# Waiting for the last expert that a rank's picks have, with the counts read ahead of the block loop

## The chip, the cores and the metric

The kernel runs on one core of one Trainium2 chip. The metric is device time in microseconds of one execution, as the median of several runs. The engines are named as the profile names them: PE (TensorE, matrix products; PEld is its weight load), DVE (VectorE), ACT (ScalarE), POOL (GpSimd) and SP (SyncE, which here issues most of the DMA transfers). A trailing q, as in SPq, means the engine's sequencer, which waits, reads registers and issues transfers.

## The reference

2048 tokens (8 sequences of 256) with 256 values each go through two layers, each an attention and a feed-forward part with a layer norm ahead of each and the input added behind. The part that matters here is the last: a mixture of 32 experts. Every token picks four experts, and its result is the weighted sum of what they give, plus a shared expert:

```python
logits = flat @ router_w.T
scores = jnp.sqrt(jax.nn.softplus(logits))
_, idx = jax.lax.top_k(scores + expert_bias, K)          # K = 4 of E = 32
topv = jnp.take_along_axis(scores, idx, axis=1)
topv = topv / (topv.sum(axis=-1, keepdims=True) + 1e-20)
probs = jnp.zeros((T, E), flat.dtype).at[jnp.arange(T)[:, None], idx].set(topv)
# for each expert: acc + p[:, None] * (silu(clip(x @ wg.T)) * clip(x @ wu.T)) @ wd.T
```

## The kernel before

Attention, the first feed-forward part and the shared expert come first; the change touches what lies behind them, and a little of what leads up to it.

**Picks and places.** DVE finds a token's four experts and sorts them by number, highest first. `pick` (tokens x 16 tiles x 4 ranks x 32 experts) holds ones and zeros: rank 0 is the pick with the highest expert number, rank 3 that with the lowest. From counts by expert follows each token's row in `rows_by_expert`, a list in DRAM sorted by expert; `find_slots` works out the places batch by batch (five batches), and POOL scatters the rows (line 891). After the last batch, `count_blocks` on DVE counts each expert's rows and the blocks of 128 rows that they fill; `upto[e]` is the number of blocks through expert e. PE spreads some of these values over all partitions (`spread`, line 1518), and `place_blocks` writes the tables that the loop reads: a block's first row (`start_i`), its expert, the number of trips, and `stored_i` (lines 1926 and 1930).

**The block loop.** Blocks are worked on in order of expert, as a pipeline over the engines. SP loads a block's 128 rows into one of four buffers `xb` (line 733). PE turns the rows (line 1614), multiplies with the gate and up weights (1625), turns the hidden rows (1632) and multiplies with the down weights (1636). ACT copies and takes tanh, DVE clips, multiplies, and reads each row's tag, which says where the result goes (2157 to 2169). POOL stores each block's 128 results to `results_by_rank` in DRAM (line 927), a list by rank and token. `y_stored[q]` counts the landed stores of the blocks with number q modulo 4. The steps are issued four blocks to a trip. On SP, loads 0 to 7 stand ahead of its loop; from block 4 on, a load waits until the tag of the block before it in the same buffer has been read (`dest_read`). The loop `sp.Fori(2, trips)` begins with block 8; each of its trips reads four first rows with one read, then issues four loads. On PE, the loop's entry likewise stands behind the turning of block 8; ACT enters its loop at block 8 as well.

**Gathering by rank.** Results of rank k lie in rows k x 2048 to (k+1) x 2048. When SP has issued the last block's load it reads, for rank 3, 2 and 1 in turn, four values of `stored_i` (line 745: a load from memory into a register and a check of its range), waits for `y_stored` of all four residues (line 748), and issues two loads of 1 MB each for that rank (line 597). The values give the blocks through a fixed expert: a token's lowest pick can be expert 28 at most, the next 29, the next 30, since the others lie above. Rank 0 waits for all stores, and is loaded in four parts of 512 KB. DVE (even tiles) and PE (odd tiles, as a product with a diagonal matrix) multiply each rank's rows with their weights and add them up, and SP writes the output in eight parts (lines 758 and 760).

**What sets the order.** Every engine's order is written out by hand; each runs its list in order, and semaphores hold it where it needs another's work. SP's transfers leave in the order in which they stand in its list.

Of the kernel before, what the change touches and what calls it, by code (L numbers as in the profile page):

```python
# [8 lines left out]
ALU = mybir.AluOpType  # L9
ACT = mybir.ActivationFunctionType  # L10
AX = mybir.AxisListType
F32 = mybir.dt.float32
# [4 lines left out]
P = 128  # L17
SEQS, SEQ, D = 8, 256, 256
TOKENS = SEQS * SEQ
# [205 lines left out]
def two_block_kernel(nc, x_in, wqkv0, wproj, bproj, wffn, debias, wdown, center, slope,  # L225
                     wqkv1, bq1, bk1, bv1, router, ebias, wexp_in, out):
    ctx = ExitStack()
    with ctx:
# [174 lines left out]
        start_i = sb("start_i", [1, BLOCKS], I32)  # L403

        trips_i = sb("trips_i", [1, 2], I32)
        stored_i = sb("stored_i", [1, 2 * (TOPK - 1) * 4], I32)
        spread_w = cut(arena, SPLITS_AT, TOPK * len(PE_TILES) * P, "p (k i q) -> p k i q", k=TOPK, i=len(PE_TILES))
        yg = cut(arena, ONE_AT, TOPK * TILES * D, "p (k t d) -> p k t d", k=TOPK, t=TILES)
# [208 lines left out]
        def _(sp):  # L617
# [98 lines left out]
            sp.wait_ge(divided[1], SEQS * QT)  # L716
            load_experts(16, 22)
            load_experts(25, 27)
            sp.wait_ge(values_made, 1)
            load_experts(30, EXPERTS)  # L720
            trips = block_trips(sp)
            sp.wait_ge(scattered, TILES * TOPK * 16)
# [12 lines left out]
            starts = starts_of(0, 8)  # L735
            for b in range(8):
                load_block(starts[b], b, b % 4, b >= 4)
            with sp.Fori(2, trips) as i:
                starts = starts_of(4 * i, 4)
                for j in range(4):  # L740
                    load_block(starts[j], 4 * i + j, j, True)
            sp.wait_ge(blocks_ready, 2)
            for n, k in enumerate(range(TOPK - 1, 0, -1)):
                at = (TOPK - 1 + n) * 4
                stored = [sp.value_load(stored_i[0:1, at + q:at + q + 1], min_val=(n + 1) * TOKENS // P * 4,
                                        max_val=BLOCKS * 4) for q in range(4)]
                for q in range(4):
                    sp.wait_ge(y_stored[q], stored[q])
                for half in range(2):
                    load_results(sp, k, half * TILES // 2, TILES // 2, rank_gathered[k - 1][half])  # L750
            for q in range(4):
# [466 lines left out]
        def _(pe):  # L1218
# [288 lines left out]
            def count():  # L1507
# [3 lines left out]
                                    start=(t == 0), stop=(t == TILES - 1))  # L1511
                ins.then_inc(counts_ready, 1)

            def spread():

                pe.wait_ge(values_made, 1)
                for i in range(4):
                    ins = pe.matmul(bank[6][:, i * P:i * P + BLOCKS], vec[:, i:i + 1].broadcast_to([P, P]),
                                    ident[:, 0:BLOCKS], start=True, stop=True)
                ins.then_inc(spread_ready, 1)  # L1520
# [25 lines left out]
            def attention(n):  # L1546
# [38 lines left out]
                if n:  # L1585
                    shared_up(1)
                    shared_up(2)
                    turn_rows(SEQS - 1)
                    logits(len(BATCHES) - 1)
                    ranks(len(BATCHES) - 2)  # L1590
                    shared_down(1)
                    shared_up(3)
                    ranks(len(BATCHES) - 1)
                    count()
                    shared_down(2)
                    spread()
                    shared_down(3)

            front()
            attention(0)  # L1600
# [89 lines left out]
        def _(dve):  # L1690
# [221 lines left out]
            def place_blocks():  # L1912
                dve.wait_ge(spread_ready, 1)
                starts, owners, froms, ends = (bank[6][:, i * P:i * P + BLOCKS] for i in range(4))
                dve.tensor_copy(start_i[:, :], starts[0:1, :])
                dve.tensor_copy(eb_i[:, :], owners[0:1, :])
                dve.tensor_scalar(tagb, owners, TAG, None, ALU.mult)
                then(dve.tensor_scalar(valid, froms, iota_p[:, 0:1], None, ALU.is_le))
                then(dve.scalar_tensor_tensor(out=valid, in0=ends, scalar=iota_p[:, 0:1], in1=valid,
                                              op0=ALU.is_gt, op1=ALU.mult))  # L1920
                then(dve.scalar_tensor_tensor(out=pad, in0=valid, scalar=0.0, in1=trash, op0=ALU.is_equal, op1=ALU.mult))
                then(dve.tensor_scalar(trips_i[:, 0:1], upto[0:1, EXPERTS - 1:EXPERTS], float(3 - 4 * FEWEST), None, ALU.add))
                dve.tensor_scalar(trips_i[:, 1:2], trips_i[:, 0:1], 2, None, ALU.logical_shift_right).then_inc(blocks_ready, 1)
                lowest = EXPERTS - TOPK
                n, by_block = (TOPK - 1) * 4, [1, TOPK - 1, 4]
                then(dve.scalar_tensor_tensor(out=stored_i[:, 0:n].rearrange("p (k q) -> p k q", q=4),
                                              in0=upto[0:1, lowest:EXPERTS - 1].unsqueeze(2).broadcast_to(by_block), scalar=3.0,
                                              in1=iota32[0:1, 0:4].unsqueeze(1).broadcast_to(by_block),
                                              op0=ALU.add, op1=ALU.subtract))
                dve.tensor_scalar(stored_i[:, n:], stored_i[:, 0:n], 2, 4, ALU.logical_shift_right,  # L1930
                                  ALU.logical_shift_left).then_inc(blocks_ready, 1)
# [122 lines left out]
            def attention(n):  # L2054
# [27 lines left out]
                if n:  # L2082
# [7 lines left out]
                    top_four(len(BATCHES) - 1)  # L2090
                    pick_four(len(BATCHES) - 1)
                    shared_clip(2)
                    find_slots(len(BATCHES) - 1)
                    shared_hidden(2)

# [183 lines left out]
```

## Time and profile before

| what | us |
|---|---|
| median of 3 runs | 630.58 |
| lowest and highest of them | 630.38, 634.15 |
| the profiled execution's own time | 627.01 |
| its span in the trace | 625.2 |
| PE busy (share of the span) | 548.4 (88%) |
| DVE, ACT, POOL busy | 431.9, 352.1, 243.0 |

The page lists the busy time of each engine; the chain of waits follows the last instruction back to what released it, step by step, so that its shares say on which engine the time went. A time in the trace counts from the span's start. The block loop runs from about 450 to 603 us, the gathering from 594 us to the end.

### The profile page before, as it was taken

To read this page: it belongs to the slowest core of one execution; us is meant where nothing else is said; L and a number is where in the kernel's file an instruction comes from. 1 tells how busy PE (TensorE), PEld (TensorE's weight loads), DVE (VectorE), ACT (ScalarE), POOL (GpSimd) and SP (SyncE) were. 2 spreads that over 40 slices of the span, in tenths; PEclk is the share of its full clock that TensorE was granted. 3 is DMA by queue.
4 is the path that set the end of the run, shared out by engine and by line. 5 is a ranking of instruction groups with operands and counts; after the bars stand their busy time and mean duration, and the time that the engine had idled before them with its cause. 6 is when DMAs were issued, how large, how long until landed. Compare 5 with 4: busy or idle time off the path is not lost.

```text
span 625.2 us, 14150 instructions
## 1 busy us (share of the span) xinstructions
PE 548.4 (88%) x4202; PEld 394.0 (63%) x4203; DVE 431.9 (69%) x1296; ACT 352.1 (56%) x902; POOL 243.0 (39%) x341
## 2 busy tenths in 40 slices
PE   3999898999979899899898988787499999999986
PEld 2565555665458764576666765455378787788864
DVE  4558887788047886677788683557367787777755
ACT  2553566776726578357664656443146565666662
POOL 2352100000243213266544545467525555555530
PEclk9999999999899799999998988698989999999999
DMA  8599807000680005777305262155434444445499
GB/s 257 172 305 284 251 20 194 3 3 3 203 208 1 2 0 167 213 232 252 130 13 204 77 229 71 52 192 190 150 102 150 151 149 141 153 152 152 144 377 345
DMA packets 49536, 95.21 MB, mean 152 GB/s; under 512 B 8580, under 2 KB 40524, under 8 KB 46924
## 3 DMA queue, kind: packets, MB, share of 16 engines
q1 hardware_dynamic: 41804, 75.34, 39.2%
q0 software_dynamic: 7680, 19.21, 8.2%
q8 instruction: 29, 0.48, 0.3%
q14 instruction: 23, 0.19, 0.1%
HBM read 58.54 MB, written 35.59 MB: 151 GB/s over the span
## 4 chain that ended last, share of the span: by engine, by line
PE 57%; DVE 19%; DMA 7%; ACT 6%; issue 5%; POOL 5%; DVEq 0%; SPq 0%; ACTq 0%; POOLq 0%
PE banks L1625 10%; PE banks L1424 6%; PE banks L1636 6%; PE banks L1380 5%; PE banks L1241 4%; DVE mx L1944 4%; PE banks L1445 4%; POOL rows_by_expert L891 4%; DVE mx L1941 3%; PE banks L1614 3%; PE banks L1316 3%; PE banks L1247 2%; DMA arena<-negT 2%; DMA arena<-results_by_rank 2%; PE banks L1451 2%
## 5 line engine op out<-in xcount | busy, mean ns | idle before, releaser
L1096 ACT ACTIVATE arena<-banks 128x512 f32<-128x512 f32 (+1 forms) x256 | 129.6, 549 | 81.0 <-PE banks L1424 44.2
L927 POOL DMA_INDIRECT results_by_rank<-attn_w,goes x80 | 77.9, 974 | 77.1 <-ACT attn_w L1174 35.8
L1424 PE MATMUL banks<-arena 98*128 98x256 bf16 (+1 forms) x512 | 88.7, 268 | 15.3 <-ACT arena L1096 5.2
L1380 PE MATMUL banks<-arena 96*128 96x256 bf16 (+1 forms) x512 | 81.3, 263 | 5.1 <-DVE mx L1941 2.5
L1941 DVE TENSOR_REDUCE mx<-banks 128x4 f32<-128x1024 f32 x64 | 75.9, 1220 | 14.3 <-PE banks L1380 14.3
L1625 PE MATMUL banks<-arena,attn_w 128*128 x320 | 84.1, 386 | 0.4 <-issue 0.3
L891 POOL DMA_INDIRECT rows_by_expert<-arena,bpb x64 | 63.9, 998 | 51.6 <-ACT arena L1096 29.3
L1424 PEld LDWEIGHTS banks<-arena 98*128 98x128 bf16 x512 | 43.6, 101 | 48.0 <-ACT arena L1096 18.5
L1944 DVE TENSOR_REDUCE mx<-banks 128x4 f32<-128x1024 f32 (+1 forms) x48 | 57.6, 1222 | 19.0 <-PE banks L1384 18.9
L1380 PEld LDWEIGHTS banks<-arena 96*128 96x128 bf16 x512 | 49.7, 98 | 20.4 <-issue 5.6
L1625 PEld LDWEIGHTS banks<-arena,attn_w 128*128 128x128 f32 x320 | 55.7, 194 | 5.5 <-issue 1.1
L2138 DVE TENSOR_SCALAR attn_w<-banks 128x256 f32<-128x256 f32 x80 | 34.0, 425 | 31.4 <-PE banks L1625 26.8
L1636 PE MATMUL banks<-arena,attn_w 128*128 x160 | 49.8, 393 | 5.0 <-issue 3.1
L1168 ACT ACTIVATE attn_w<-attn_w 128x128 f32<-128x128 f32 x80 | 24.8, 310 | 51.1 <-DVE attn_w L2138 51.1
L812 POOL DMA_DIRECT2D arena<-negT x24 | 12.1, 509 | 98.3 <-ACT negT L1028 98.3
L1384 PE MATMUL banks<-mask_s,identb 128*128 128x128 bf16 x256 | 41.0, 223 | 0.0
L1636 PEld LDWEIGHTS banks<-arena,attn_w 128*128 128x128 f32 x160 | 28.6, 190 | 16.3 <-issue 13.2
L1614 PE MATMUL banks<-ident,pvs 128*128 128x128 f32 x160 | 31.3, 279 | 7.5 <-DMA pvs<-rows_by_expert 7.5
L1445 PE MATMUL banks<-arena 128*17 128x256 f32 x512 | 34.6, 388 | 1.1 <-ACT pvs L1037 1.1
L899 POOL TENSOR_SCALAR_AFFINE_SELECT arena<-arena 128x256 f32<-128x256 f32 x64 | 26.1, 418 | 22.1 <-ACT arena L1096 22.0
L1163 ACT ACTIVATE attn_w<-banks 128x256 f32<-128x256 f32 x80 | 30.1, 376 | 7.8 <-PE banks L1614 7.7
L804 POOL TENSOR_TENSOR arena<-arena 128x512 bf16<-128x512 f32 x16 | 18.2, 1158 | 40.2 <-ACT arena L939 40.2
(246 smaller groups left out, 1103.7 us busy)
## 6 DMA issues: line engine op xcount, KB each, us to landing
arena<-parts_dram SPq DMA_DIRECT2D x72, 256.0 KB, 4.1
pvs<-rows_by_expert SPq DMA_DIRECT2D x80, 130.0 KB
parts_dram<-arena SPq DMA_DIRECT2D x24, 384.0 KB, 3.5
arena<-results_by_rank SPq DMA_DIRECT2D x6, 1024.0 KB, 9.7
arena<-in SPq DMA_DIRECT2D x2, 2304.0 KB
rows_by_expert<-zero SPq DMA_DIRECT2D x1, 4160.0 KB, 24.1
arena<-in SPq DMA_DIRECT2D x2, 1920.0 KB
arena<-in SPq DMA_DIRECT2D x3, 768.0 KB
```

The costliest lines, as they stand in the source:

```text
L891: pool.indirect_dma_start(xs, bass.IndirectOffsetOnAxis(ap=slot[:, t, k:k + 1], axis=0), xn4[:, t, :], None).then_inc(scattered, 16)
L927: pool.indirect_dma_start(ys, bass.IndirectOffsetOnAxis(ap=goes[:, j:j + 1], axis=0), yb[j], None).then_inc(y_stored[j], 16)
L1096: act.activation(p_ring[n][:, i % P_RING, :], st_bank[RING_AT[n]["s", b, s] % 3][:, 0:P_WIDTH[n]], ACT.Exp, scale=HD ** -0.5).then_inc(exp ...
L1380: ins = pe.matmul(dst[:, a * nk:(a + 1) * nk], q_rows(n, slice(0, STACK), h0 + a, b, qt * P, P), k_rows(n, slice(0, STACK), h0 + a, b, 0, ...
L1384: ins = pe.matmul(dst[:, a * nk + nk - P:(a + 1) * nk], identb[:, :], mask_s[:, :], start=False, stop=True)
L1424: ins = pe.matmul(dst[:, at:at + SEQ - q0], keys, q_rows(n, slice(0, ROWS), s, b, q0, SEQ - q0), start=True, stop=(n == 0 or b < POOL_MASKS))
L1445: ins = pe.matmul(pv_bank[rows, col:col + SEQ], vals, p[:, kt * SEQ:(kt + 1) * SEQ], start=(kt == 0), stop=(kt == QT - 1))
L1614: ins = pe.transpose(bank[p][:, k * P:(k + 1) * P], xb[:, q, k * P:(k + 1) * P], ident[:, :])
L1625: ins = pe.matmul(bank[2 + p][:, 0:2 * INNER], xbT[:, p, k, :], experts[:, bass.ds(e * EW + k * 2 * INNER, 2 * INNER)], start=(k == 0), st ...
L1636: pe.matmul(bank[6 + p][:, 0:D], hidT[:, p, :], experts[:, bass.ds(e * EW + 2 * KD * INNER, D)], start=True, stop=True).then_inc(y_ready, 1)
L1941: ins = dve.tensor_reduce(out, src.rearrange("p (q h k) -> p q h k", q=QT, k=nk), AX.X, ALU.max)
L1944: ins = dve.tensor_reduce(out, src.rearrange("p (h k) -> p h k", k=nk), AX.X, ALU.max)
```

## The change

PE sums, for ranks 1 to 3, over all partitions whether a token there picked expert e with that rank. For this, DVE takes a maximum over the 16 tiles of `pick` (ranks 1 to 3, 3 x 32 values a partition) into `has_pick`, ahead of `find_slots` of the last batch, and PE multiplies it with ones, behind the shared expert's last part. DVE then takes, where the sum is over zero, the expert's `upto`, and the maximum of these for each rank: the blocks through the last expert that this rank's picks have. `stored_i` is made from these three values in place of those of the fixed experts 28 to 30; as rank 1 now stands first in it and rank 3 last, SP reads the places in that order.

On SP, the wait for `stored_i` and the reads of all twelve values move from behind the loop to between the load of block 7 and the loop; the waits on `y_stored` and the loads by rank stay behind it. The semaphore `values_made` is now raised by the new reduction as well, so those that waited for 1 wait for 2.

```diff
+        has_pick = sb("has_pick", [P, (TOPK - 1) * EXPERTS], F32)
+        upto_last = sb("upto_last", [1, TOPK - 1], F32)
...
-            sp.wait_ge(values_made, 1)
+            sp.wait_ge(values_made, 2)
             load_experts(30, EXPERTS)
             trips = block_trips(sp)
             sp.wait_ge(scattered, TILES * TOPK * 16)
...
             starts = starts_of(0, 8)
             for b in range(8):
                 load_block(starts[b], b, b % 4, b >= 4)
+            sp.wait_ge(blocks_ready, 2)
+            stored = [[sp.value_load(stored_i[0:1, at + q:at + q + 1], min_val=n * TOKENS // P * 4, max_val=BLOCKS * 4)
+                       for q in range(4)] for n, at in ((n, (TOPK - 1 + TOPK - 1 - n) * 4) for n in range(1, TOPK))]
             with sp.Fori(2, trips) as i:
                 starts = starts_of(4 * i, 4)
                 for j in range(4):
                     load_block(starts[j], 4 * i + j, j, True)
-            sp.wait_ge(blocks_ready, 2)
             for n, k in enumerate(range(TOPK - 1, 0, -1)):
-                at = (TOPK - 1 + n) * 4
-                stored = [sp.value_load(stored_i[0:1, at + q:at + q + 1], min_val=(n + 1) * TOKENS // P * 4,
-                                        max_val=BLOCKS * 4) for q in range(4)]
                 for q in range(4):
-                    sp.wait_ge(y_stored[q], stored[q])
+                    sp.wait_ge(y_stored[q], stored[n][q])
                 for half in range(2):
                     load_results(sp, k, half * TILES // 2, TILES // 2, rank_gathered[k - 1][half])
...
+            def last_picks():
+
+                pe.matmul(bank[5][:, 2 * P:2 * P + (TOPK - 1) * EXPERTS], ones[:, :], has_pick[:, :], start=True, stop=True
+                          ).then_inc(spread_ready, 1)
+
             def spread():
 
-                pe.wait_ge(values_made, 1)
+                pe.wait_ge(values_made, 2)
...
                     shared_down(3)
+                    last_picks()
...
-                lowest = EXPERTS - TOPK
                 n, by_block = (TOPK - 1) * 4, [1, TOPK - 1, 4]
+                by_expert = [1, TOPK - 1, EXPERTS]
+                each = has_pick[0:1, :].rearrange("p (k e) -> p k e", e=EXPERTS)
+                dve.wait_ge(spread_ready, 2)
+                then(dve.scalar_tensor_tensor(out=each, in0=bank[5][0:1, 2 * P:2 * P + (TOPK - 1) * EXPERTS].rearrange(
+                                                  "p (k e) -> p k e", e=EXPERTS), scalar=0.0,
+                                              in1=upto[0:1, :].unsqueeze(1).broadcast_to(by_expert),
+                                              op0=ALU.is_gt, op1=ALU.mult))
+                then(dve.tensor_reduce(upto_last[:, :], each, AX.X, ALU.max))
                 then(dve.scalar_tensor_tensor(out=stored_i[:, 0:n].rearrange("p (k q) -> p k q", q=4),
-                                              in0=upto[0:1, lowest:EXPERTS - 1].unsqueeze(2).broadcast_to(by_block), scalar=3.0,
+                                              in0=upto_last[:, :].unsqueeze(2).broadcast_to(by_block), scalar=3.0,
...
                     shared_clip(2)
+                    dve.tensor_reduce(has_pick[:, :].rearrange("p (k e) -> p k e", e=EXPERTS),
+                                      pick[:, :, 1:TOPK, :].rearrange("p t k e -> p k e t"), AX.X, ALU.max
+                                      ).then_inc(values_made, 1)
                     find_slots(len(BATCHES) - 1)
```

## Rows read from the trace of the kernel before

**Rows 1.** The page's chain that ended last, shares of the span by engine.
```profile
PE 57%; DVE 19%; DMA 7%; ACT 6%; issue 5%; POOL 5%; DVEq 0%; SPq 0%; ACTq 0%; POOLq 0%
```

**Rows 2.** Window: us, busy of engines (x instructions), PEclk, DMA share, GB/s.
```profile
469.00:474.00 5.00, 5.00 (x28) 4.39 (x29) 3.43 (x19) 3.03 (x12) 2.69 (x3) 1.00 0.47 146
```

**Rows 3.** The chain in order of time, near the end: start, us, what.
```profile
594.92 6.73 DMA results_by_rank<-attn_w,goes
...
602.09 12.27 DMA arena<-results_by_rank
```

**Rows 4.** Window in the tail, columns as in rows 2.
```profile
596.00:598.00 2.00, 0.96 (x6) 0.52 (x4) 1.54 (x7) 0.77 (x3) 1.05 (x1) 1.00 0.97 401
```

**Rows 5.** The page's costliest groups: POOL's stores of results.
```profile
L927 POOL DMA_INDIRECT results_by_rank<-attn_w,goes x80 | 77.9, 974 | 77.1 <-ACT attn_w L1174 35.8
```

**Rows 6.** SP in order of time in the tail: start, us, line, what.
```profile
590.28 0.33 SPq L733 DMA_DIRECT2D pvs<-rows_by_expert  x1
...
594.13 0.81 SPq L597 DMA_DIRECT2D arena<-results_by_rank  x2
...
597.34 0.95 SPq L597 DMA_DIRECT2D arena<-results_by_rank  x2
...
601.73 0.81 SPq L597 DMA_DIRECT2D arena<-results_by_rank  x2
```

**Rows 7.** SP's waits, 590.4 to 602: total us, times, longest.
```profile
SPq L748 <- DMA results_by_rank<-attn_w,goes: 1.7, 2, 1.0
```

**Rows 8.** Groups by line and form, DVE: busy, mean ns, idle before.
```profile
L2005 DVE TENSOR_REDUCE products<-arena 128x128 bf16<-128x512 f32 x3 | 3.1, 1020 | 0.1
L2028 DVE TENSOR_REDUCE pk<-arena 128x16 f32<-128x512 f32 x3 | 2.1, 686 | 0.1
```

**Rows 9.** DVE in order of time around the last batch's slots.
```profile
432.03 0.22 DVE L2021 SCALAR_TENSOR_TENSOR arena<-iota,banks 128x64 f32<-128x64 f32 x1 [2.48 <-PE banks L1502]
...
433.20 0.17 DVE L2029 CAST bpb<-pk 128x8 uint32<-128x8 f32 x1
```

**Rows 10.** POOL in order of time: first scatter of the last batch.
```profile
438.90 0.96 POOL L891 DMA_INDIRECT rows_by_expert<-arena,bpb  x1 [0.30 <-issue]
```

**Rows 11.** Windows with half clock and a pause, columns as in rows 2.
```profile
211.70:219.30 7.60, 7.60 (x31) 6.88 (x32) 6.52 (x25) 4.34 (x10) 1.21 (x2) 0.55 0.01 3
...
434.80:437.70 2.90, 2.90 (x7) 2.36 (x8) 2.67 (x10) 0.63 (x1) 1.99 (x3) 0.50 0.25 92
...
446.50:453.40 6.90, 0.00 (x0) 0.00 (x0) 0.00 (x0) 0.51 (x1) 1.92 (x2) 0.86 0.31 98
453.50:458.20 4.70, 4.61 (x13) 3.38 (x14) 1.20 (x5) 1.35 (x4) 0.00 (x0) 0.50 0.20 53
```

**Rows 12.** SP's waits, 445 to 480, for the scattered rows.
```profile
SPq L725 <- DMA rows_by_expert<-arena,bpb: 5.1, 1, 5.1
```

**Rows 13.** SP in order of time: loads of block 7 and block 8.
```profile
462.75 0.33 SPq L733 DMA_DIRECT2D pvs<-rows_by_expert  x1
...
464.39 0.34 SPq L733 DMA_DIRECT2D pvs<-rows_by_expert  x1
```

**Rows 14.** SP's waits between those two loads (463.1 to 464.5).
```profile
SPq L733 <- DVE tag L2157: 0.6, 1, 0.6
```

**Rows 15.** Line 745's loads: duration ns min/median/max, first and last start.
```profile
L745 SPq TENSOR_LOAD <-stored_i x12: 261/269/455, 590.8 to 600.1; - x12
```

**Rows 16.** The chain at the loop's start: reading eight starts, first block's landing.
```profile
450.56 0.56 SPq L725
...
451.31 2.13 DMA pvs<-rows_by_expert
```

**Rows 17.** PE in order of time: block 8 turned, then the loop's entry.
```profile
466.93 0.38 PE L1614 MATMUL banks<-ident,pvs 128*128 128x128 f32 x2
...
468.99 0.69 PE L1636 MATMUL banks<-arena,attn_w 128*128 x2 [0.81 <-ACT attn_w L1180]
```

**Rows 18.** POOL in order of time: block 73's store.
```profile
591.64 0.96 POOL L927 DMA_INDIRECT results_by_rank<-attn_w,goes  x1 [0.78 <-DVE goes L2169]
```

## The prediction

> **What bounds the kernel now.** I read the page's chain first, then followed it through the last 180 us with windows, then SP's own timeline at the two places that the change touches. The chain's shares show a kernel bound by PE [rows 1], and inside the expert loop that is literal: in a stretch near the loop's start PE is busy all 5.00 of 5.00 us at full clock [rows 2]. So a time lost once by PE inside the loop is not given back later. The end is different. Block 75's store takes 6.73 us to land, a rank's load 12.27 us [rows 3], and the DMA share is 0.97 once these loads run [rows 4]: the tail is bound by transfers. There are 80 stores, so 80 blocks [rows 5].
>
> In the tail SP issues the last block's load at 590.28, rank 3 at 594.13, rank 2 at 597.34, rank 1 at 601.73 [rows 6]. Behind rank 3's issue (594.13 + 0.81 = 594.94) lie 2.40 us until rank 2's, and SP waited for nothing there: its waits at L748 are two, 1.7 us together, the longer 1.0 [rows 7]. Those 2.40 us are four reads and four waits. Rank 1's gap is 601.73 - 598.29 = 3.44, less a wait of 1.0 again 2.44; rank 3's is 594.13 - 590.61 = 3.52, less 0.7 it is 2.8, with the loop's exit in it.
>
> **Ahead of the blocks.** The change gives DVE a reduction of 1536 elements to 96. Reductions of 512 elements took 686 and 1020 ns; three times that is 2.1 to 3.1 us [rows 8]. It goes where DVE idles 2.48 us ahead of 432.03 [rows 9], so the last slots come 0 to 0.6 us late. They are ready at 433.37, and POOL takes up the last batch only at 438.90 [rows 9, 10]: hidden, with 5.5 us of cover. The one matmul over 96 columns comes behind the shared part, where PE does nothing from 446.5 to 453.4 [rows 11]; the two short DVE operations follow it, and SP then still waits for scatters (5.1 us at L725 [rows 12]). The second step on the semaphore for loading the last experts is passed before the first is today. All of this: nothing.
>
> **The reads ahead of the loop.** By the reference's own arithmetic on its default inputs, the blocks through expert 26, 28, 30 and 31 are 67, 74, 76 and 79 (80 after padding to fours, as in rows 5). Rank 3's last expert is 26, rank 2's is 28, rank 1's is 30; the fixed bounds were 28, 29 and 30. So the waits go from blocks 74, 75, 76 to 67, 74, 76. But SP issues in order, and comes to rank 3 only after the last block's load at 590.28. By then 67 blocks are long stored, so the lower count saves the wait of 0.7, and the reads that are now behind SP save the other 2.8: rank 3 starts about 3.1 us sooner (591.0 for 594.13).
>
> The price is at the loop's front. Twelve reads now stand between the load of block 7 (462.75) and that of block 8 (464.39) [rows 13]. SP waits only 0.6 us there for DVE's tags [rows 14]. Three times 2.40 is 7.2 with the twelve waits, which stay behind; I take 6.8 for the reads alone (ends: 12 x 0.27 = 3.2, were only the loads themselves to count [rows 15], and 3 x 2.8 = 8.4). I stay by 2.40, as it is the same four instructions with no wait in between. Block 8 is then issued 6.8 - 0.6 = 6.2 us late, at 470.6, and lands about 2.13 us later [rows 16], at 472.7. PE turned it at 466.93 [rows 17]: 5.8 us late. Behind the waiting SP stand blocks 9 to 11, behind PE's wait all of the loop. Back comes the 0.81 us that PE waits for ACT's entry into its loop ahead of 468.99 [rows 17], as ACT now enters during the stall. **Cost: 5.0 us.**
>
> PE then stands idle nearly 6 us, and this kernel shows what follows: after the 6.9 us without PE work up to 453.4 the granted clock is 0.50, the 1.2 GHz level, from 453.5 to 458.2 [rows 11]. PE is the bound, so half clock for 4.8 us loses **2.4 us**. Ends: 2.9 us at half clock after another pause (1.5), and 7.6 us at a mean of 0.55, of which 6.8 are at half (3.4) [rows 11]. I take the middle, as that pause is the nearest in length and has the same work behind it.
> The Trainium skill (TensorE: Matmul & The Clock Gate, "HAM oscillation — how this bites in real kernels") speaks against the change here: a matmul loop that stops for a DMA starts again at the throttled clock, and the extra time is half of the throttled time. Rows 11 agree; by the stall alone, without that rule, the sum would be 2.4 lower.
>
> **The tail.** Rank 3's 2 MB start 3.1 us sooner, into a DMA that is not full then. But block 73's store starts at 591.64 [rows 18], and rank 2 needs blocks through 73 (74 of them). Today it lands before the loads begin, by 594.13; once loads run, a store takes up to 6.73 [rows 3], so rank 2 can go at about 598.3, 1.0 later than today's 597.34. Rank 1 still needs block 75 and stays at 601.7. I take 3.1 - 1.0 = **2.1 us gained** (ends 0 and 3.1).
>
> **Sum:** 5.0 + 2.4 - 2.1 = +5.3. The profiled execution took 627.01 (span 625.2), so 632.3; the median of the three runs is 630.58, 3.6 above it, so 635.9. Ends: 5.0 + 1.5 - 3.1 = +3.4 and 6.6 + 3.4 - 0 = +10.0 (8.4 us of reads less 0.6, 0.4 and 0.8); if the reads cost 3.2, the clock does not fall and all of 3.1 is gained: -1.7.
>
> **Rivals.**
> *The reads are hidden, and the kernel is faster.* Place: SP between blocks 7 and 8. Cover there is 0.6 us of waiting, 0.4 between landing (464.39 + 2.13) and use, and 0.8 of ACT's entry. If twelve reads cost under 1.8 us, only the tail is left: -2.1, 628.5. It decides where a read costs about 0.33 us (12 x 0.33 = 3.9, less 1.8, meets the 2.1); above, it is slower. For it: eight block starts were read in 0.56 us [rows 16], and a load alone is 0.27. Against: those eight came in one load without a range check, while these twelve with theirs took 2.40 a rank in the trace. Chance 0.10.
> *The tail gives nothing.* If the order of transfers only changes while the DMA stays full, 3.1 us of head start are eaten by slower stores, which hold back the last blocks and with them rank 0: +7.4, 638.0. For it: share 0.97 [rows 4] and a store at 6.73. Against: the DMA has room before 594. Chance 0.20.
> The Trainium skill (DMA: Bandwidth & Descriptors, "Issuing engines are not separate DMA queues") has POOL's and SP's transfers interleave on the same 16 engines; by this rule alone the stores pay for loads that come sooner, which is this rival. Rows 3 and 6 agree so far as a store landed late once loads ran.
> *The clock stays low longer*, as in the 6.8 us: +6.3, 636.9. Chance 0.10.
> *The change does not do what it says*: the count comes out no lower for rank 3, which then waits for block 73 as today, so that only the reads move: +7.4, 638.0. Chance 0.05.
>
> **How the numbers follow.** The forecast has 0.55: 635.9, its own range 634 to 638. The range over the cases, 632.0 to 639.5, leaves out the hidden reads (0.10) and the far high end. A change under 1% (6.3 us) cannot be told from none here. Slower by more: most of the two cases at +7.4 (0.21), half of the low clock (0.06), the forecast's upper end (0.07): 0.34. Faster by more than 1% needs twice the tail's whole head start: 0.03. Within: 0.63.
>
> **What would show it.** Right: SP's load of block 8 some 7.8 us after that of block 7 instead of 1.64; PE idle near 5.8 us waiting for that transfer, then a granted clock of 0.50 for some 5 us; rank 3's load within 0.5 us of SP's last block load; rank 2's load no more than 1 us from where it stands now relative to that; the last output some 2 us closer to the last block load. Wrong: a gap of PE at block 8 under 2 us (reads cheap), the reads standing elsewhere in SP's order, DVE's reduction making POOL wait ahead of the last batch, or no half clock behind the stall.

## The result, and the profile after

The changed kernel takes 637.34 us (median of 10 runs, 633.23 to 641.21) against 630.48 (10 runs, 623.81 to 634.15). The ratio after to before is 1.0123, with a 95% interval of 1.0082 to 1.0163: slower by about 1.2%. The ratio leaves out slow runs, those more than 1.5% above the fastest of their kernel, so it is not quite that of the medians (1.0109). The profiled execution took 635.39 with a span of 633.6, against 627.01 and 625.2.

I cut both spans at two points that each kernel has: SP's first block load and its last.

| us | before | after | difference |
|---|---|---|---|
| span's start to the first block load | 451.31 | 452.51 | +1.2 |
| first block load to the last | 138.98 | 145.78 | +6.8 |
| of it, gap between the loads of blocks 7 and 8 | 1.65 | 7.78 | +6.1 |
| of it, from block 8's load to the last | 125.89 | 125.91 | 0.0 |
| last block load to the end of the span | 34.97 | 35.33 | +0.4 |

The first row is nothing that I can put down to the change. Over the twelve kernels of the experiments, most of which have the changed front, this point lies anywhere from 448.4 to 457.3, and the experiment that keeps the whole front and puts the reads back is not slower than the kernel before. The loss is in the second row, and the tail gave nothing. In the second row 0.65 us are left beside the gap: they lie ahead of block 7's load (12.09 us behind the first block load for 11.44). Two experiments with the same code up to there take 11.57 and 11.58, so I do not put them down to the reads.

SP in order of time, kernel after (start, duration, line, what): the loads of blocks 7, 8 and the last one, then the loads by rank. These answer to [rows 13] and [rows 6].

```profile
464.60 0.33 SPq L735 DMA_DIRECT2D pvs<-rows_by_expert  x1
472.38 0.34 SPq L735 DMA_DIRECT2D pvs<-rows_by_expert  x1
...
598.29 0.33 SPq L735 DMA_DIRECT2D pvs<-rows_by_expert  x1
598.98 0.85 SPq L599 DMA_DIRECT2D arena<-results_by_rank  x2
606.89 0.81 SPq L599 DMA_DIRECT2D arena<-results_by_rank  x2
609.81 0.84 SPq L599 DMA_DIRECT2D arena<-results_by_rank  x2
617.91 1.75 SPq L599 DMA_DIRECT2D arena<-results_by_rank  x4
```

472.38 - 464.60 is the gap of 7.78. What fills it is line 741 (duration ns min/median/max, first and last start), which answers to [rows 15]:

```profile
L741 SPq TENSOR_LOAD <-stored_i x12: 262/268/293, 465.0 to 471.1; - x12
L741 SPq FUSED_REGOPS  x12: 147/147/165, 465.3 to 471.4; - x12
L741 SPq SEQ_ASSERT  x12: 18/18/18, 465.5 to 471.6; - x12
```

The twelve reads follow each other from 465.0 to 471.1, so one takes 6.1 / 11 = 0.55 us, of which the load itself is less than half. PE meets the gap so (order of time; in brackets the idle time before an operation and what ended it), answering to [rows 17]:

```profile
468.98 0.27 PE L1639 MATMUL banks<-ident,attn_w 128*128 128x128 f32 x1
474.46 0.69 PE L1621 MATMUL banks<-ident,pvs 128*128 128x128 f32 x2 [5.21 <-DMA pvs<-rows_by_expert]
```

And these are the windows of the stall and behind it (columns as in rows 2), answering to [rows 11] and [rows 2]:

```profile
469.30:474.40 5.10, 0.00 (x0) 0.00 (x0) 0.87 (x6) 0.49 (x2) 0.96 (x1) 0.71 0.30 89
474.50:478.20 3.70, 3.70 (x11) 2.75 (x12) 1.27 (x7) 1.00 (x4) 0.96 (x1) 0.50 0.16 45
478.30:483.00 4.70, 4.70 (x27) 4.09 (x27) 3.17 (x16) 2.85 (x11) 1.92 (x2) 1.00 0.38 105
```

PE stands idle 5.21 us, works 3.70 us at a granted clock of 0.50 (the 1.2 GHz level), and from 478.3 on has full clock.

At the end, POOL stores block 73 (first row, order of time), and the chain of waits has these three steps behind it (start, duration, what), answering to [rows 18] and [rows 3]:

```profile
599.65 0.95 POOL L928 DMA_INDIRECT results_by_rank<-attn_w,goes  x1 [0.79 <-DVE goes L2186]
```

```profile
599.65 7.19 DMA results_by_rank<-attn_w,goes
611.10 6.79 DMA results_by_rank<-attn_w,goes
619.22 8.39 DMA arena<-results_by_rank
```

Rank 3 is now issued 0.69 us behind the last block load (598.98 - 598.29), where it was 3.85 [rows 6]. But block 73's store, which begins just behind it, takes 7.19 us to land, at 606.84, and SP's load of rank 2 stands at 606.89, right behind that. In the kernel before that store started at 591.64 [rows 18] and had landed when rank 3 was issued at 594.13 [rows 6], within 2.5 us.

### The profile page after: what moved, and what is told of

Read it like the earlier page. It is cut to its first block, busy times and chain, and to the rows that moved or that the text cites. A ratio compares the mean times of both kernels' runs of the same rounds, so it can differ in the third digit from the quotient of the medians.

```text
span 633.6 us, 14157 instructions
## 1 busy us (share of the span) xinstructions
PE 555.1 (88%) x4204; PEld 399.0 (63%) x4205; DVE 436.5 (69%) x1299; ACT 352.8 (56%) x902; POOL 241.9 (38%) x341
## 4 chain that ended last, share of the span: by engine, by line
PE 56%; DVE 19%; DMA 7%; ACT 5%; POOL 5%; issue 5%; SPq 1%; DVEq 0%; POOLq 0%; ACTq 0%
PE banks L1632 10%; PE banks L1425 7%; PE banks L1381 6%; PE banks L1643 5%; PE banks L1242 5%; PE banks L1446 4%; POOL rows_by_expert L892 4%; DVE mx L1958 4%; DVE mx L1955 3%; PE banks L1621 3%; PE banks L1317 3%; PE banks L1248 2%; DMA results_by_rank<-attn_w,goes 2%; PE banks L1452 1%; PE banks L1385 1%
## 5 line engine op out<-in xcount | busy, mean ns | idle before, releaser
L1381 PE MATMUL banks<-arena 96*128 96x256 bf16 (+1 forms) x512 | 83.3, 268 | 5.0 <-DVE mx L1955 2.5
L1632 PE MATMUL banks<-arena,attn_w 128*128 x320 | 85.6, 391 | 0.4 <-issue 0.3
L1643 PE MATMUL banks<-arena,attn_w 128*128 x160 | 50.3, 396 | 5.0 <-issue 3.1
```

The source lines that it names most:

```text
L1381: ins = pe.matmul(dst[:, a * nk:(a + 1) * nk], q_rows(n, slice(0, STACK), h0 + a, b, qt * P, P), k_rows(n, slice(0, STACK), h0 + a, b, 0, ...
L1632: ins = pe.matmul(bank[2 + p][:, 0:2 * INNER], xbT[:, p, k, :], experts[:, bass.ds(e * EW + k * 2 * INNER, 2 * INNER)], start=(k == 0), st ...
L1643: pe.matmul(bank[6 + p][:, 0:D], hidT[:, p, :], experts[:, bass.ds(e * EW + 2 * KD * INNER, D)], start=True, stop=True).then_inc(y_ready, 1)
```

## The experiments

My theory after the result: the loss is the reads in SP's order at the loop's front, plus half clock behind the stall; and the tail gains nothing, since rank 3's head start only changes the order of transfers. The rivals: the front of the change (reduction, matmul, DVE) costs something; the stall is paid only once, without the clock; the tail's gain is there, but another wait hides it.

**The reads alone, in the kernel before.** Fixed bounds and all else as before; only the wait and the twelve reads move:

```diff
                 load_block(starts[b], b, b % 4, b >= 4)
+            sp.wait_ge(blocks_ready, 2)
+            stored = [[sp.value_load(stored_i[0:1, at + q:at + q + 1], ...)
+                       for q in range(4)] for n, at in ...]
             with sp.Fori(2, trips) as i:
...
-            sp.wait_ge(blocks_ready, 2)
...
-                    sp.wait_ge(y_stored[q], stored[q])
+                    sp.wait_ge(y_stored[q], stored[n][q])
```

> The kernel before with nothing but the twelve reads moved to between blocks 7 and 8; the bounds stay those of the fixed experts. Theory A: load of block 8 7.8 us behind that of block 7, first to last block load about 145.8 us, the time 0.8 to 1.2% above the kernel before, as the change itself. In the tail rank 3 then waits for block 73's store (some 3.5 us behind the last block load) and rank 2 follows at once; if starting rank 3 early is worth something, the tail (last block load to the end of the span) is longer than the 35.3 us of the changed kernel, if it costs something, shorter. Rival B: clearly less than the change's loss.

Measured: 1.0115 of the kernel before (1.0068 to 1.0162), which is the whole change's ratio. SP and PE in order of time in this kernel:

```profile
463.17 0.33 SPq L733 DMA_DIRECT2D pvs<-rows_by_expert  x1
...
471.25 0.34 SPq L733 DMA_DIRECT2D pvs<-rows_by_expert  x1
```

```profile
473.33 0.69 PE L1613 MATMUL banks<-ident,pvs 128*128 128x128 f32 x2 [5.81 <-DMA pvs<-rows_by_expert]
```

The gap is 8.08 us, PE's stall 5.81, first to last block load 146.46 (+7.5 on the kernel before), and the last block load to the end 35.03. So moving the reads makes the loss. With the fixed bounds rank 3 starts no sooner, as it still waits for block 73's store: 3.84 us behind the last block load (598.27), for 3.85 before. But rank 2 follows it at once, 5.48 us behind the last block load for 7.06, and the tail is no shorter for that. The first load of each (SP in order of time; the row for rank 3 has both of its loads):

```profile
602.11 0.82 SPq L597 DMA_DIRECT2D arena<-results_by_rank  x2
...
603.75 0.32 SPq L597 DMA_DIRECT2D arena<-results_by_rank  x1
```

**All but the reads.** The changed kernel with the reads put back behind the loop, four ahead of each rank; front and lower counts stay:

```diff
-            sp.wait_ge(blocks_ready, 2)
-            stored = [[sp.value_load(...) for q in range(4)] for n, at in ...]
             with sp.Fori(2, trips) as i:
...
+            sp.wait_ge(blocks_ready, 2)
             for n, k in enumerate(range(TOPK - 1, 0, -1)):
+                at = (2 * TOPK - 3 - n) * 4
+                stored = [sp.value_load(...) for q in range(4)]
...
-                    sp.wait_ge(y_stored[q], stored[n][q])
+                    sp.wait_ge(y_stored[q], stored[q])
```

> The changed kernel with its twelve reads put back behind the loop, four ahead of each rank; the counts by pick stay. Theory A (the reads ahead of the loop are the whole loss): load of block 7 to load of block 8 1.6 us again (7.8 with the reads ahead), first block load to last block load 139 us (138.97 before, 145.78 after), and the time within 0.3% of the kernel before. Rival B (the reduction, the matmul and the two short DVE operations ahead of the loop cost something): first block load still about 1.2 us late, and the time 0.2% or more above the kernel before.

Measured: 0.9974 (0.9947 to 1.0001). The loads of blocks 7 and 8 are 1.58 us apart:

```profile
465.75 0.33 SPq L735 DMA_DIRECT2D pvs<-rows_by_expert  x1
...
467.33 0.34 SPq L735 DMA_DIRECT2D pvs<-rows_by_expert  x1
```

The front of the change therefore costs nothing that can be measured, and the lower counts bring nothing certain: the tail is 34.95 us, the kernel before has 34.97.

**The reads where SP waits anyway.** In the profile after, SP's waits from 452 to 460 us hold one for the tag of a block (total us, times, longest), ahead of the load of block 4:

```profile
SPq L735 <- DVE tag L2174: 4.5, 1, 4.5
```

Eight reads at 0.55 us are 4.4, so I put those of ranks 3 and 2 there, and left rank 1's behind the loop. In these diffs `counts(n)` reads the four values of one rank, with n = 0 for rank 3, 1 for rank 2 and 2 for rank 1:

```diff
-            for b in range(8):
-                load_block(starts[b], b, b % 4, b >= 4)
...
+            for b in range(4):
+                load_block(starts[b], b, b, False)
             sp.wait_ge(blocks_ready, 2)
+            ahead = [counts(0), counts(1)]
+            for b in range(4, 8):
+                load_block(starts[b], b, b % 4, True)
...
+                stored = ahead[n] if n < 2 else counts(n)
```

> The changed kernel with eight reads (ranks 3 and 2) between the loads of blocks 3 and 4, where SP waits 4.5 us for a tag anyway, and rank 1's four behind the loop, ahead of its wait. Theory A: eight reads at 0.55 are 4.4 us and vanish in that wait; block 7 to 8 1.6 us, first to last block load 139 us. Rank 3 starts 0.7 us behind the last block load as in the changed kernel. If the head start is worth 2.1 us, as predicted, the tail is 33 us and the time 0.3% below the kernel before; if it is worth nothing (theory C: block 73's store, slowed by rank 3's load, holds back rank 2), the tail is 35 us and the time equal to before.

Measured: 0.9976 (0.9939 to 1.0013). The loss is gone, rank 3's early start is kept (0.68 us behind the last block load), and there is still no gain that the interval shows. An interval this wide could hide the 2.1 us that were predicted. But the kernel with the reads behind the loop, whose rank 3 starts 3.10 us behind its last block load, has the same ratio (0.9974), so there is no sign that the early start by itself is worth anything.

**PE kept at work in the stall.** The changed kernel, and 20 products that nobody uses ahead of block 8:

```diff
+            for _ in range(20):
+                pe.matmul(bank[0][:, D:D + P], ident[:, :], ones[:, :], start=True, stop=True)
             start_step(8, 2, e, 8, 0)
```

> The changed kernel with twenty matmuls of 128 columns into an unused half of a bank, on PE ahead of the turning of block 8, so that PE works through 4.4 of the 5.2 us of its stall. If the half clock behind the stall is a part of the loss (theory A with its clock term), the granted clock stays 1.00 and the first to last block load falls from 145.8 to 143.5 to 144.5 us (half of the 3.84 us at half clock that follow the stall in the changed kernel, or the predicted 2.4). Rival: the blocks behind the stall are not bound by PE's clock, and the stretch stays within 0.4 us of 145.8.

PE in order of time, and the window behind (columns as in rows 2):

```profile
464.19 4.63 PE L1672 MATMUL banks<-ones,ident 128*128 128x128 f32 x40
470.21 0.44 PE L1621 MATMUL banks<-ident,pvs 128*128 128x128 f32 x2 [1.39 <-DMA pvs<-rows_by_expert]
```

```profile
470.16:474.06 3.90, 3.10 (x16) 2.46 (x17) 1.38 (x7) 1.80 (x6) 0.96 (x1) 1.00 0.27 70
```

The gap at SP is as long as ever (8.06), but behind it the clock is 1.00, and first to last block load takes 143.77: 2.0 us less than after (145.78), 2.7 less than with the reads alone (146.46). Counted from block 7's load on, where alone the products can act, it is 1.5 and 2.9. So the clock has a part in the loss, of about 2 us by these rows. The size is rough: it rests on one profile of each kernel, and the kernels that have no reads between block 7's load and the loop have anywhere from 138.25 to 139.83 us from first to last block load. Over many runs the ratio is 1.0102 (1.0051 to 1.0153), too wide to see 2 us. The other 5 stay, as the block still comes late.

**Four reads instead of twelve** between block 7 and the loop (rank 3's; the others behind):

```diff
-            stored = [[sp.value_load(...) for q in range(4)] for n, at in ...]
...
+            first_four = counts(0)
...
+                stored = counts(n) if n else first_four
```

> The changed kernel with only rank 3's four reads ahead of the loop, the other eight behind it, four ahead of each rank. Price by theory A, 0.55 us a read: 2.2 us, of which 0.6 is waited anyway: block 7 to 8 is 3.2 us, PE stalls about 1.2 us ahead of block 8, 0.8 of it given back at the loop's entry, no fall of the clock: first to last block load 139.5 us or less. Rival (any SP work there costs the full stall and the clock with it): 141 us or more.

Gap 3.53 us, first to last block load 140.96 where 139.5 or less was expected, ratio 1.0051 (1.0015 to 1.0087). PE in order of time:

```profile
474.88 0.44 PE L1627 MATMUL banks<-ident,pvs 128*128 128x128 f32 x2 [1.51 <-DMA pvs<-rows_by_expert]
475.16 1.03 PE L1638 MATMUL banks<-arena,attn_w 128*128 x4
477.27 0.69 PE L1649 MATMUL banks<-arena,attn_w 128*128 x2 [1.09 <-issue]
```

The gap is longer by 1.9, and PE stands 1.51 and then still 1.09 at the loop's entry. The granted clock is 1.00 from 474.53 to 478.43. So the gap goes by the number of reads (1.9 us for four, 6.1 for twelve); behind this short stall there is no half clock; and the entry's idle time, which the long stall swallowed, is not given back, which is what the expectation had wrong.

**Rank 3 held back.** As the kernel with eight reads in the wait, but rank 3 waits for rank 2's counts (`ahead[1]`):

```diff
-                    sp.wait_ge(y_stored[q], stored[q])
+                    sp.wait_ge(y_stored[q], ahead[1][q] if n == 0 else stored[q])
```

> The kernel of e3_in_idle (reads hidden, counts by pick) with rank 3's load held until rank 2's blocks have landed too (block 73). If it is rank 3's load that keeps block 73's store from landing, that store lands 3.8 us behind the last block load (8.3 in e3_in_idle, 8.6 in the changed kernel), rank 3 starts at 3.8 and rank 2 at 5.5. Theory C (the head start is worth nothing): the tail, last block load to end of span, stays at 34.8 to 35.3 us. Rival (the head start is worth 2 us, other things hid it): the tail grows by 1.5 us or more against 34.78.

Ratio 0.9985 (0.9953 to 1.0018); tail 35.19. Rank 2 is now issued 4.8 us behind the last block load, where it was 7.1 in the kernel before, and rank 3 just ahead of it. Rank 3 early and rank 2 late, or both in the middle: the end stays where it is.

**A rank without its wait.** Three kernels ask which wait stands behind it. They load other rows than the ranks need. First rank 2 with rank 3's rows and counts, then rank 0 with rank 1's rows and no wait for the last stores, then both:

```diff
-                stored = ahead[n] if n < 2 else counts(n)
+                stored = ahead[0] if n < 2 else counts(n)
...
+                    first, source = half * TILES // 2, 3 if k == 2 else k
...
```

> The kernel of e3_in_idle, but rank 2's two loads fetch rank 3's rows a second time, so that they need not wait for block 73: 4 MB can be asked for at once, 0.7 us behind the last block load; the sums of rank 2 are then made of other rows. Theory C1 (the head start is lost because rank 2 has to wait for block 73's late store, 7 us after rank 3 was issued, so that the queue runs dry): the tail falls from 34.8 to 33 us or less. Theory C2 (loads that start among the last blocks' stores only push these stores back, and the bytes moved by 15 us behind the last block load stay the same): the tail stays within 0.7 us of 34.8, or grows.

```diff
-            for q in range(4):
-                sp.wait_ge(y_stored[q], trips * 16)
+            rows = ys[TOKENS:2 * TOKENS, :].rearrange("(p t) d -> p t d", t=TILES)
...
```

> The kernel of e3_in_idle, but rank 0's four loads fetch rank 1's rows, so that they follow rank 1's load at once (about 12.4 us behind the last block load) and wait for no last store; the last sums are then made of other rows. If the end hangs on the last store alone (theory D), the tail falls from 34.8 to 33 us or less. If the full DMA alone sets it (theory V), the order in SP's queue is the same and already full, and the tail stays within 0.5 us of 34.8. If both bounds lie close together, little changes here (34.3 or more) and more in e12.

> The kernel of e7_rank3_twice (rank 2 need not wait for block 73) with rank 0's loads as in e11: neither bound by a store is left but rank 1's. If both bounds lie close together, so that freeing one alone showed nothing, the tail falls here to 33.3 us or less. If the bytes alone count, so that loads started earlier just run beside the stores for the same sum, it stays at 34.3 us or more.

Tails 34.76, 35.53 and 33.30 us; ratios 0.9994 (0.9962 to 1.0026), 1.0038 (0.9996 to 1.008) and 1.0015 (0.9982 to 1.0048). Neither wait alone is what holds the end. With both gone the profiled execution has 1.5 us less tail than the others, and its chain at the end (start, duration, what) holds none of the loads by rank, where those of the two others hold rank 0's; it goes from block 73's store to PE's work:

```profile
590.72 7.52 DMA results_by_rank<-attn_w,goes
599.66 3.45 PE banks L1695 x16
603.12 12.29 PE banks L1701 x56
```

The comparison of many runs does not confirm the 1.5 us, so whether the end has two bounds close together stays open; shown is that neither wait alone sets it.

**Fewer loads among the last stores, or earlier ones.** Rank 1, too, waits for all stores, which leaves the transfers of the last stores nearly to themselves:

```diff
-                    sp.wait_ge(y_stored[q], ahead[1][q] if n == 0 else stored[q])
+                    sp.wait_ge(y_stored[q], ahead[1][q] if n < 2 else trips * 16)
```

> The kernel of e5_hold_rank3 with rank 1's load held too, until all stores have landed, so that the last stores run beside rank 3's and 2's loads alone. Theory D: the last store, which lands 19.2 us behind the last block load in every kernel so far, lands at 17 us or sooner, ranks 1 and 0 follow with 4 MB in 10.2 us, and the tail is 34.5 us or less against 35.2. Theory V: the DMA is full from 4 us on in e5_hold_rank3, so every idle stretch is lost: the tail grows by 1 us or more.

Then half of rank 3 ahead of that, one tile each, between the block loads of SP's last trip:

```diff
+                for t in range(3 * j, min(3 * j + 3, 8)):
+                    load_results(sp, TOPK - 1, t, 1, rank_gathered[TOPK - 2][0])
```

> As e10_hold_rank1, with eight of rank 3's tiles loaded one by one behind the first three block loads of SP's last trip, so that 1 MB less is moved behind the last block load and what is early has landed before block 73's store starts. Theory D (the end hangs on the last store's landing; rank loads beside the stores push it back): last store lands by 16.5 us, the tail is 33 to 33.5 us, and the kernel 0.4 to 0.6% faster than the kernel before. Theory V (only the bytes and the full DMA count): 1 MB less but idle DMA while rank 1 is held, so 34.5 us or more.

And, with rank 1's own counts, half of rank 3 among all four loads of the last trip (two tiles behind each):

```diff
+                for t in range(2 * j, 2 * j + 2):
+                    load_results(sp, TOPK - 1, t, 1, rank_gathered[TOPK - 2][0])
+            load_results(sp, TOPK - 1, TILES // 2, TILES // 2, rank_gathered[TOPK - 2][1])
```

> The kernel of e3_in_idle with SP's last trip written out: behind each of its four block loads stand two of rank 3's tiles (128 KB each), the other eight tiles follow in one load behind the last block's. So 1 MB of the 8 is asked for while the DMA engines are half idle (share 0.56 in the 3 us ahead of the last block load). If room in the DMA is what the tail lacks, the end comes 1.5 to 2.5 us earlier than in e3_in_idle, and the kernel is 0.3 to 0.5% faster than the kernel before. If stores and block loads are pushed back as in the changed kernel's tail, PE stalls in the last trip and the time is that of e3_in_idle or longer.

Tails 37.71, 36.53 and 35.02; ratios 1.0047 (1.0015 to 1.0079), 0.9999 (0.9972 to 1.0027) and 0.9994 (0.9962 to 1.0025). Each missed the gain that I had hoped for. Holding rank 1 brings the last store's landing only from 19.3 to 18.6 us behind the last block load, and the DMA stands half idle meanwhile, as this window of the first (columns as in rows 2) shows. In the second that store has landed by 17.3, and the tail is longer all the same. In the third, too, SP's wait for block 73's store leaves a hole:

```profile
605.38:608.38 3.00, 2.37 (x12) 1.68 (x10) 1.94 (x5) 3.00 (x11) 0.00 (x0) 1.00 0.50 112
```

```profile
600.15:603.15 3.00, 1.97 (x9) 1.41 (x10) 1.76 (x8) 0.90 (x4) 1.79 (x2) 1.00 0.52 204
```

So the delayed stores are not alone what sets the end either: an earlier last store, bought with idle DMA time, shortens nothing. No kernel here is shown to be faster than the one before; several, the two with the reads behind and in the wait among them, are level with it.

## Why the prediction was right or wrong

The forecast was a kernel slower by 5.3 us at 635.9; it is slower by 6.9 in the medians, at 637.34. The range holds that. The likeliest case, a change within 1%, does not hold the measured 1.2%, though 1% lies inside the interval. **The step that failed is the tail:** 2.1 us of gain were put in, and 0.4 us of loss came out. Without that term the sum is the rival "the tail gives nothing", +7.4 and 638.0, and that is about the time that came out. The reason that this rival gives, slower stores that hold back rank 0, is not shown: with rank 0's wait left out the tail was still 35.53.

- *Ahead of the blocks: nothing.* Held, by the run with the reads behind (0.9974). The reduction took 2.81 us (2.1 to 3.1 predicted); the last slots are ready at 435.65 + 0.32, and POOL took up the first scatter of the last batch at 440.09. That is a cover of 4.1 us for 5.5, so against POOL the slots came 1.4 us later, where 0 to 0.6 was predicted; it stayed hidden. Two rows of DVE and one of POOL in order of time, after:

```profile
431.76 2.81 DVE L2107 TENSOR_REDUCE has_pick<-arena 128x96 f32<-128x1536 f32 x1
...
435.65 0.32 DVE L2043 CAST bpb<-pk 128x8 uint32<-128x8 f32 x1
```

```profile
440.09 0.96 POOL L892 DMA_INDIRECT rows_by_expert<-arena,bpb  x1 [0.30 <-issue]
```

- *The reads: 6.8 us, of which 6.2 late.* Twelve at 6.1 / 11 are 6.65; the gap grew by 6.1. Held, and by taking the whole cost of a read from SP's own tail [rows 6, 7] instead of the load's 0.27 [rows 15]; only the 0.4 taken off for the waits that stay behind was a guess.
- *PE 5.8 us late at block 8, 0.8 of it back.* Held: from block 7's load to block 8's turning it is 474.46 - 464.60 = 9.86 us, for 466.93 - 462.75 = 4.18 [rows 13, 17], 5.7 late; PE's idle time in it is 5.21, and 5.81 with the reads alone. In neither does PE wait for ACT at the loop's entry any more, as it did for 0.81 [rows 17].
- *Half clock, 4.8 us, 2.4 lost.* Held, 0.55 us under: 3.70 us at 0.50 lose 1.85 by this row, and the run that kept PE at work won some 2 us (1.5 to 2.9 from block 7's load on). The Trainium skill (TensorE: Matmul & The Clock Gate, "HAM oscillation — how this bites in real kernels") puts the loss of a throttled stretch at half its length; by that rule the 3.70 us cost 1.85, and that run's 1.5 to 2.9 is around it.
- *First to last block load, the sum of these: +7.4.* 6.8 after (0.65 of it ahead of block 7's load), 7.5 with the reads alone.
- *The tail: -2.1.* Its pieces came about as said. Rank 3 starts 3.2 us sooner (0.69 behind the last block load for 3.85), so it no longer waits for block 73. Block 73's store is slow (7.19 us where 6.73 was assumed), so rank 2 goes 8.60 us behind the last block load for 7.06 (597.34 - 590.28), later by 1.5 where 1.0 was predicted. Rank 1 stays (11.52 for 11.45). What was wrong is the subtraction "3.1 - 1.0": it turned the head start of one rank's load into time of the kernel. The rows to see it in were there. The chain at the end [rows 3] goes through block 75's store and a load by rank that was issued behind it, and my own text has that rank 1 "stays at 601.7". A load that starts sooner off this chain can only help by making room, and the windows behind the last block load show that it made none here. In the kernel before, five stretches of 3 us from 590.28 on:

```profile
590.28:593.28 3.00, 3.00 (x18) 2.62 (x17) 2.52 (x11) 1.76 (x8) 1.53 (x2) 1.00 0.34 110
593.28:596.28 3.00, 2.70 (x14) 2.10 (x13) 2.23 (x12) 1.64 (x7) 1.92 (x2) 1.00 0.55 149
596.28:599.28 3.00, 1.97 (x9) 1.12 (x8) 1.70 (x9) 1.43 (x5) 1.67 (x2) 1.00 0.99 392
599.28:602.28 3.00, 3.00 (x15) 2.64 (x15) 0.46 (x2) 0.60 (x3) 1.30 (x2) 1.00 1.02 419
602.28:605.28 3.00, 3.00 (x16) 2.62 (x15) 2.94 (x8) 3.00 (x12) 1.19 (x1) 1.00 1.00 411
```

and the same from 598.29 on in the kernel after:

```profile
598.29:601.29 3.00, 3.00 (x19) 2.62 (x18) 2.59 (x12) 1.87 (x9) 1.59 (x3) 1.00 0.60 158
601.29:604.29 3.00, 2.65 (x13) 2.04 (x12) 2.15 (x11) 1.53 (x6) 1.84 (x2) 1.00 0.98 336
604.29:607.29 3.00, 1.22 (x5) 0.43 (x3) 1.35 (x7) 0.91 (x4) 0.95 (x1) 1.00 0.95 374
607.29:610.29 3.00, 2.73 (x7) 2.19 (x8) 0.67 (x4) 1.04 (x4) 1.41 (x2) 0.62 0.89 281
610.29:613.29 3.00, 3.00 (x13) 2.58 (x12) 3.00 (x8) 3.00 (x12) 1.56 (x2) 0.81 0.98 328
```

The last two columns are the DMA's busy share and GB/s. After has the second stretch full at once (0.98 for 0.55), and then moves 374, 281 and 328 GB/s where before moved 392, 419 and 411. Summed over the 15 us (3 us times each rate) that is 4.43 MB after and 4.44 MB before: in these two the head start is used up within this stretch. The Trainium skill (DMA: Bandwidth & Descriptors, "Issuing engines are not separate DMA queues") has transfers of all issuers interleave on the same 16 engines; the trace agrees with it in block 73's store, issued by POOL, which takes 7.19 us behind SP's loads and had taken under 2.5 ahead of them.

The windows after show one thing more that the prediction did not have. From 604.29 to 607.29 PE was busy only 1.22 of 3.00 us, and the granted clock fell to half behind that; before, it stayed at 1.00. PE's two longest idle times there, after (order of time):

```profile
605.63 0.33 PE L1639 MATMUL banks<-ident,attn_w 128*128 128x128 f32 x1 [1.03 <-DVE attn_w L2168]
...
607.56 0.81 PE L1643 MATMUL banks<-arena,attn_w 128*128 x2 [1.02 <-ACT attn_w L1181]
```

The run that kept PE at work ahead of block 8 loads the ranks in the same order, and has full clock at the same distance from its last block load (592.20). The two windows, the kernel after first:

```profile
608.00:611.40 3.40, 3.40 (x10) 2.69 (x9) 1.78 (x7) 2.03 (x7) 2.21 (x3) 0.50 0.92 289
```

```profile
601.90:605.30 3.40, 3.40 (x17) 2.99 (x17) 2.22 (x7) 2.62 (x10) 2.77 (x3) 1.00 0.97 382
```

That run's tail is 35.29 us, as long as the 35.33 of the kernel after, so the clock in the tail does not explain the missing gain. It also moved more in the 15 us behind its last block load, 4.84 MB by the same sum, and ended no sooner: the bytes moved by then do not set the end alone either.

Shown, then: the reads at that place make the loss, some 2 us of it by the clock; an earlier rank 3 or rank 2 is not seen to shorten the tail in any kernel that does the whole work. Open: what does set the end of the tail, as neither of the two waits, nor the bytes of the first 15 us, nor the clock explains it alone; why the DMA engines, as busy by their share (0.98), move 336 GB/s in one stretch and 392 in another, and whether the 1.5 us of the kernel without two waits are real.

## What to carry to other kernels

Reading registers "ahead of the loop" is not free where the engine that reads is the one that feeds the loop: count each read whole, with its check and its register work (0.55 us here, twice the load), set it against the slack of that engine at that place (0.6 us), and look along its list for a wait long enough to hold it (4.5 us, four loads further up). A stall ahead of a loop that PE bounds can be paid with PE's clock on top, as the one of 5.2 us was here. And before a transfer's earlier start is booked as a gain, look whether the chain that ends last goes through it; where it went through another transfer on the same full DMA, as here, the earlier start only changed the order.

## What the runs showed of the hardware

- A small store behind large loads lands much later: under 2.5 us before, 7.19 after, for the same block's 128 rows. The prediction had a figure near this (6.73); rank 2 came 1.5 us later by it, where 1.0 was predicted.
- A stall of 5.2 us was followed by 3.70 us at the lower clock, one of 1.51 us by none; 4.63 us of useless products in the stall kept the clock at full. Shorter idle times do not always leave it at full: in the tail of the kernel after, 3.4 us at half clock followed a stretch with PE busy 1.22 of 3.00 us and no idle time over 1.03.
- The long stall swallowed the 0.81 us of the loop's entry; the short one did not (1.09 us remained).
